# The last stage of a fused graph and FFN kernel: one group's steps spread over three rounds, with the packed candidates in two separate batches

### What does this kernel compute?

```python
def blk_fn(xx):
    t = jnp.max(xx[:, None, :] + Wt[None, :, :], axis=-1) + bt
    z = t[:, :, None]
    cvx = jnp.max(z * sl_cvx[None] + of_cvx[None], axis=-1)
    ccv = jnp.min(z * sl_ccv[None] + of_ccv[None], axis=-1)
    return s * cvx + (1.0 - s) * ccv
trop = jax.lax.map(blk_fn, xb).reshape(T, FFN)
classical = jax.nn.gelu(xf @ Wc + bc, approximate=False)
g = jax.nn.sigmoid(xf @ Wg + bg)
fused = g * trop + (1.0 - g) * classical
out = fused @ Wd + bd
```

### Which lines change?

The order of the candidates in an iteration becomes tiles 0 and 1 of group g, packed batch 0 of group g-1, tile 2 of g, packed batch 1 of g-1, tile 3 of g, then the merges of g-1. Hinge steps, functions and output are those of group g-2, so the loop has two more iterations than groups. T, top, rest and YE get two copies, xna three. The first four candidates of the next group's tile 0 are issued between the turns of Z. The copy of `taken` moves to ScalarE, the operation on `OPEN` to the end of the stage for all groups at once, and the bias `bd` is added by a bf16 matmul of three rows in place of a f32 one of one row.

```diff
-        T = [carve_ex(NH) for _ in range(G4)]
+        T = [[carve_ex(NH) for _ in range(G4)], [m1_f[:, j * NH:(j + 1) * NH] for j in range(G4)]]
...
-                pe.matmul(BOUT[:, :], ones[0:1, :], bdrow[:, :], start=True, stop=False, skip_group_check=True)
+                pe.matmul(BOUT[:, :], onesb[0:3, :], bdrows[:, :, :].rearrange("p j d -> p (j d)"), start=True, stop=False, skip_group_check=True)
...
+        def batches(g):
+            order = [("T", g, 0), ("T", g, 1), ("S", g - 1, 0), ("T", g, 2), ("S", g - 1, 1), ("T", g, 3)]
+            return [b for b in order if 0 <= b[1] < NG]
...
 TensorE
+                    if g >= 1 and g <= NG:
+                        if at == ("T0", 3):
+                            slot_numbers(g - 1)
+                        elif at == ("T0", 7):
+                            slot_rows(g - 1)
+                        elif at == ("T1", 0):
+                            slots_turned(g - 1)
+                        elif at == ("T1", 3):
+                            pe.wait_ge(bm_read, (g - 1) * FILLS + F_XT)
+                            turn_onehots(("S", g - 1, 0))
...
+                    if 1 <= g <= NG:
+                        merges(g - 1)
+                        x_turned(g - 1)
+                        for j in range(G4):
+                            turn_z(g - 1, j)
+                            if ("T", g + 1, 0) in NUMBER:
+                                candidate(("T", g + 1, 0), j)
...
 ScalarE
+                    slots = 1 <= g <= NG
+                    if g >= 2:
+                        act.wait_ge(z_ready, (g - 1) * G4)
+                    lines(0, 0, 2)
+                    onehots(("T", g, 1))
+                    lines(0, 2, ENTRIES)
                     if g >= 1:
+                        normalised(g + 1)
                     functions(0)
+                    if slots:
+                        act.wait_ge(bm_filled, (g - 1) * FILLS + F_ROWS + 1)
+                        act.copy(YO, BM[:, 0:YW])
+                        act.copy(taken[:, 2 * (g - 1):2 * g], BM[:, P:YW]).then_inc(bm_read, 1)
+                    first(("T", g, 1))
+                    if slots:
+                        act.wait_ge(bm_filled, (g - 1) * FILLS + F_SLOTT + 1)
+                        act.copy(slotT, BM[:, :]).then_inc(bm_read, 1)
+                    lines(1, 0, 4)
+                    if slots:
+                        onehots(("S", g - 1, 0))
+                    else:
+                        onehots(("T", g, 2))
+                    lines(1, 4, ENTRIES)
                     functions(1)
+                    if slots:
+                        first(("S", g - 1, 0))
+                        onehots(("T", g, 2))
...
                         for j in range(G4):
-                            act.wait_ge(z_turned, g * G4 + j + 1)
+                            act.wait_ge(z_turned, (g - 1) * G4 + j + 1)
                             act.copy(Zall.rearrange("p (c t n) -> p c t n", c=NC, t=G4)[:, :, j, :],
                                      BZ[j][:, :].rearrange("p (c n) -> p c n", c=NC)).then_inc(z_ready, 1)
-                        if g < NG - 1:
-                            first(g + 1, 0)
+                            if j == 0:
+                                first(("T", g + 1, 0))
...
 VectorE
+                STEPS_AT = {("T0", 4): (0, 0), ("T0", 6): (0, 1), ("T1", 5): (0, 2), ("T1", 7): (0, 3), ("S0", 3): (1, 0),
+                            ("S0", 5): (1, 1), ("T2", 4): (1, 2), ("T2", 6): (1, 3), ("S1", 3): (2, 0), ("S1", 5): (2, 1),
+                            ("T3", 2): (2, 2), ("T3", 4): (2, 3), ("T3", 6): (3, 0)}
+                SELECT_AT = {"S0": 0, "T2": 1, "S1": 2, "T3": 3}
...
+                    if slots:
+                        open_tokens(g - 1)
+                    for name in ("T0", "T1", "S0", "T2", "S1", "T3"):
+                        b = (name[0], g if name[0] == "T" else g - 1, int(name[1]))
+                        for k in range(8):
+                            if b in NUMBER and (k >= 1 or b not in FIRST):
+                                maximum(b, k)
+                            if (name, k) in STEPS_AT:
+                                step(g, *STEPS_AT[name, k])
+                            if slots and (name, k) == ("T0", 5):
+                                slots_of(g - 1)
+                            if slots and (name, k) == ("T1", 2):
+                                slot_candidates(g - 1, 0)
+                            if slots and (name, k) == ("T1", 4):
+                                slot_candidates(g - 1, 1)
+                            if name in SELECT_AT and k < SELECT_PARTS:
+                                select(g + 1, SELECT_AT[name], k)
+                            if (name, k) == ("S0", 1):
+                                finish(g - 3)
+                        if b in NUMBER and name[0] == "T":
+                            lowest(g, b[2])
                     step(g, 3, 1)
...
-                    dve.tensor_copy(taken, YO[:, P:P + 2])
...
-                    dve.scalar_tensor_tensor(OPEN[:, g:g + 1], resto[:, 0:1], taken[:, 1:2], taken[:, 0:1],
-                                             ALU.is_gt, ALU.mult)
```

More of the change, by code:

```diff
@@ L144, in build @@
         WgT = carve(3 * P)
-        b3, b3sum = carve(4 * P)[0:3, :], carve(4 * P)[0:3, :]
-        b3p = [carve(2 * P).bitcast(BF16)[0:3, :] for _ in range(3)]
+        b3, b3sum = carve(5 * P)[0:3, :], carve(5 * P)[0:3, :]
+        b3p = [carve(5 * P // 2).bitcast(BF16)[0:3, :] for _ in range(3)]
         third = carve(3)[0:3, :]
@@ L1113, in build @@
         slotT = carve(G4 * P)
-        xna, xT4 = [carve(GW) for _ in range(2)], carve(GW)
+        xna, xT4 = [m1_f[:, (G4 + i) * GW:(G4 + i + 1) * GW] for i in range(3)], carve(GW)
         OHD = carve(8 * P // 2).bitcast(BF16)
@@ L1121, in build @@
         outs = carve(GW)
-        top = [carve(8) for _ in range(G4)]
+        top = [[carve(8) for _ in range(G4)] for _ in range(2)]
         topo = carve(R2)
-        rest = carve(8 * G4)
-        resto = carve(8)
-        taken = carve(2)
+        rest = [carve(8 * G4) for _ in range(2)]
+        resto = carve(8 * NG)
+        taken = carve(2 * NG)
         index = carve(8).bitcast(U32)
@@ L1167, in build, with after @@
         ENTRIES, STEPS = HINGES + 1, HINGES - 1
-        GATE_AFTER, GELU_AFTER = [2, 10, 18, 38], [3, 11, 19, 40]
-        OPEN_KNOWN, ROWS_TURNED = 30.5, 31.5
-        OUT_AFTER, LAST_OUT_AFTER = [24, 36, 46], 9
         F_SLOT, F_ROWS, F_SLOTT, F_XT = 0, 1, 2, 3
+        def batches(g):
+            order = [("T", g, 0), ("T", g, 1), ("S", g - 1, 0), ("T", g, 2), ("S", g - 1, 1), ("T", g, 3)]
+            return [b for b in order if 0 <= b[1] < NG]
+        NUMBER, UNIT, FIRST, MERGE = {}, {}, {}, {}
+        units = 0
+        for g in range(NG + 1):
+            for b in batches(g):
+                NUMBER[b], UNIT[b] = len(NUMBER), units
+                units += 8
+                if b[0] == "T" or b[2] == 0:
+                    FIRST[b] = len(FIRST)
+            if g >= 1:
+                MERGE[g - 1] = units
+                units += G4
+        BATCH = list(NUMBER)
+        HAND = [("T", 0, j) for j in range(G4)]
+        for g in range(NG + 1):
+            HAND += [b for b in [("S", g - 1, r) for r in range(2)] + [("T", g + 1, j) for j in range(G4)] if b in NUMBER]
+        HANDED = {b: n for n, b in enumerate(HAND)}
+        def after(b):
+            n = NUMBER[b] + 1
+            return BATCH[n] if n < len(BATCH) else None
         BZ = [BFN[0], BFN[1], BM, BFN[0]]
@@ L1215, in _, with turn_onehots @@
                 candidates_of(0)
[L1216 to L1224, removed]
-                    if g < NG - 1:
-                        candidates_of(g + 1)
-                    if g >= 1:
-                        close(m0 + 2, 2)
-                        close(m0 + 3, 3)
+                for g in range(NG + 2):
+                    m0 = (g - 2) * NC
+                    if g >= 2:
+                        pair(m0)
+                        if g >= 3:
+                            close(m0 - 1)
+                        pair(m0 + 1)
+                    if g + 1 < NG:
+                        candidates_of(g + 1)
+                    if g >= 2:
+                        close(m0)
+                        pair(m0 + 2)
+                        close(m0 + 1)
+                        pair(m0 + 3)
+                        close(m0 + 2)
+                close(NG * NC - 1)
             @block.tensor
             def _(pe):
-                def turn_onehots(q):
-                    pe.wait_ge(index_ready, q + 1)
+                def turn_onehots(b):
+                    q, n = NUMBER[b], HANDED[b]
+                    pe.wait_ge(index_ready, n + 1)
                     wait(pe, oh_differed, q)
@@ L1249, in out_matmuls @@
                     out_of(pe, g, c, out_made, [(G[m % 2], Wd[:, c, :])]).then_inc(out_summed, 1)
[L1251 to L1293, removed]
```

(156 more changed lines are left out.)

237 lines of the change are left out of this document (92 added, 145 removed).

### Where does the old version spend its time?

How to read it: one execution, slowest core, us unless ns; L and a number is a source line. 1 busy time by engine, 2 the same in 40 slices (tenths; PEclk the granted TensorE clock), 3 DMA queues, 4 the chain that set the end, 5 groups by cost and what they waited for, 6 DMA issues and landing times. The chain is left out here.

```text
span 1889.8 us, 23994 instructions
## 1 busy us (share of the span) xinstructions
PE 1467.8 (78%) x7009; PEld 846.6 (45%) x7089; DVE 1338.9 (71%) x2995; ACT 963.3 (51%) x1438; POOL 394.0 (21%) x316
## 2 busy tenths in 40 slices
PE   1792999999979677868769778687687787876873
PEld 1571565666647333434434334344344343443432
DVE  5587544444437777787787887887887878878864
ACT  1660223333337327557466466574664665756734
POOL 1000000000001002232332232332322313323224
PEclk9795999999989889889889898898898998988986
DMA  6110000000000000000000000000000000000000
GB/s 160 45 44 1 1 0 0 0 0 0 0 1 0 1 1 1 1 6 6 1 6 3 4 6 1 6 6 1 7 6 1 6 1 6 6 1 6 6 1 12
DMA packets 27422, 17.11 MB, mean 9 GB/s; under 512 B 3243, under 2 KB 25020, under 8 KB 27324
## 3 DMA queue, kind: packets, MB, share of 16 engines
q1 hardware_dynamic: 25212, 11.75, 2.3%
q10 hardware_dynamic: 2112, 4.19, 0.8%
HBM read 11.74 MB, written 4.19 MB: 8 GB/s over the span
## 5 line engine op out<-in xcount | busy, mean ns | idle before, releaser
L1275 PE MATMUL ps<-WP,work 128*128 128x512 bf16 x2224 | 568.9, 396 | 124.7 <-ACT work L1363 117.5
L1519 DVE SCALAR_TENSOR_TENSOR EX<-ps,work,EX 128x512 f32<-128x512 f32 x512 | 382.9, 748 | 136.0 <-PE ps L1275 94.0
L1275 PEld LDWEIGHTS ps<-WP,work 128*128 128x128 bf16 x2304 | 221.1, 101 | 417.1 <-ACT work L1363 138.1
L817 ACT ACTIVATE work<-ps,c,sc 128x512 f32<-128x512 f32 x128 | 99.7, 779 | 246.6 <-PE ps L773 246.4
L1519 DVE SCALAR_TENSOR_TENSOR work<-ps,work 128x512 f32<-128x512 f32 x240 | 180.0, 750 | 56.9 <-PE ps L1275 40.6
L842 DVE SCALAR_TENSOR_TENSOR work<-ps,nc,WB 128x512 f32<-128x512 f32 x128 | 95.9, 750 | 153.7 <-PE ps L778 150.9
L1207 POOL TENSOR_TENSOR work<-work 128x512 f32<-128x512 f32 x64 | 82.3, 1286 | 508.8 <-DVE work L1532 508.8
L785 PEld LDWEIGHTS ps<-Wo,work 128*128 128x128 f32 x1024 | 132.9, 191 | 61.0 <-issue 46.2
L1410 ACT ACTIVATE EX<-EX,HO,HW 128x512 f32<-128x512 f32 x192 | 143.3, 803 | 0.0
L785 PE MATMUL ps<-Wo,work 128*128 128x128 f32 x1024 | 136.4, 277 | 4.1 <-DVE work L842 4.1
L778 PE MATMUL ps<-work,W 128*128 128x512 f32 x256 | 133.1, 602 | 1.3
(11 more groups left out here) (290 smaller groups left out, 2174.3 us busy)
## 6 DMA issues: line engine op xcount, KB each, us to landing
work<-in_adj_dram SPq DMA_DIRECT2D x16, 256.0 KB, 2.7
out_dram<-work SPq DMA_DIRECT2D x16, 256.0 KB, 2.3
W<-in_L_ffn_W_dram SPq DMA_DIRECT2D x2, 512.0 KB
Wo<-in_L_ffn_Wo_dram SPq DMA_DIRECT2D x1, 512.0 KB
WtS<-in_L_ffn_Wt_dram SPq DMA_DIRECT2D x1, 256.0 KB
Wc<-in_L_ffn_Wc_dram SPq DMA_DIRECT2D x1, 256.0 KB
Wg<-in_L_ffn_Wg_dram SPq DMA_DIRECT2D x1, 256.0 KB
Wd<-in_L_ffn_Wd_dram SPq DMA_DIRECT2D x1, 256.0 KB
```

What stands on the lines that cost most here:

```text
L817: act.activation(h1[e % 2], PS[1 + e % 2][:, :], ACT.Relu, bias=c1[:, e:e + 1], scale=sc1[:, e:e + 1]).then_inc(h1_ready, 1)
L1275: last = pe.matmul(PS[u % CB4][:, :], OHT[q % 2][:, k * P:(k + 1) * P], WP[:, part, :], start=(part == 0), stop=(part == 2))
L1519: dve.scalar_tensor_tensor(dst, PS[u % CB4][:, :], bound, dst, ALU.add, ALU.max).then_inc(cand_used, 1 if second_of is None else 2)
```

### How fast was the old version?

| what | value |
|---|---|
| median of 3 runs | 1891.95 us |
| profiled execution, its own time | 1891.7 us |
| span of the profile | 1889.8 us |
| TensorE matmuls, busy | 1467.8 us (78%) |
| VectorE, busy | 1338.9 us (71%) |
| ScalarE, busy | 963.3 us (51%) |
| GpSimd, busy | 394.0 us (21%) |
| `maximum`, L1519, both forms | 382.9 + 180.0 us |
| three matmuls of a candidate, L1275 | 568.9 us |

### What did the forecast say?

VectorE, an in-order queue with holes, was taken as the bound. Start and end rounds plus 14 full rounds of 70 us gave 1140 us against 1231, 91 less: 1801, put at 1808 us allowing for new waits, range 1768 to 1868.

### What happened to the run time?

Change in run time: -5.5%.

| what | before | after |
|---|---|---|
| median | 1892.2 us (1889.56 to 1892.57, 4 runs) | 1787.92 us (1786.59 to 1789.56, 4 runs) |
| ratio | | 0.9452, 95% interval 0.944 to 0.9464 |
| span of the profile | 1889.8 us | 1787.6 us |
| VectorE busy | 1338.9 us (71%) | 1328.6 us (74%) |
| TensorE matmuls busy | 1467.8 us (78%) | 1449.3 us (81%) |

The kernel is 104 us faster. The work of VectorE is nearly the same; it is packed more closely.

The account below looks back on a forecast made before the run.

Parts of the forecast that it names:

- 62 us of own time in 75.1 us: VectorE in one four-tile group: about 62 us its own work, about 11.7 us waiting for candidates, 1.2 us before `taken`'s copy.
- a floor of 60 and some 10 us of waits: Full round after the change: floor about 60 us, plus some 10 us of short one-hot and first-maximum waits, 70 us estimated.
- the fuller pipeline: Stage after the change: first round 28 us, round without steps 50, 14 full rounds of 70, packed round 41, tail 41.
- the copy of `taken` and the operation on `OPEN`: Taken off VectorE in each group: 0.92 us for the copy, about 1 us for the `OPEN` operation.
- the 2.32 us after the merges: At group hand-over, the next maximum comes 2.32 us late; next group's first candidates and ScalarE start would overtake Z's copies.
- strongest way to end slower: ScalarE's queue: first maxima about 2.5 us late, six times a round; round about 78 us, total about 1912; slower 0.09.

### Why was the prediction right, and which terms of it were off?

The main cause of the measured 104 us is that the chain of dependent steps between a group's tiles and its packed candidates (open tokens, slot numbers, slot rows, lists, one-hots) no longer keeps VectorE and TensorE waiting: it now runs under 14 maxima of the next group's tiles 0 and 1. Over 14 full rounds a round fell from 75.0 to 68.3 us. Of these 6.7 us, 4.0 are waits of VectorE in the chain, ahead of the packed maxima (3.5 us a round before, 0.7 now) and ahead of the copy of `taken` (1.2 us before, none now); 0.9 are waits of the other maxima, and 1.8 are VectorE's other time. With one link of the chain exposed again in the new order (the packed lists and their one-hots after tile 1 rather than within it) the kernel took 1837.0 us: 49 us were lost again, and a wait of 4.46 us stood at the first packed maximum, with the clock at 0.50 in it. That hole is longer than the one in the old order, so the 49 us show that the time depends on the link being hidden and are not a share of the 104. The other links were not exposed one by one. How much of the gain comes from the waits themselves, and how much from TensorE's clock, which in the old order fell to its lower level in the chain, stays open.

- The prediction said that VectorE, in an in-order list with holes, bounds the stage, with 62 us of own time in 75.1 us. The trace after agrees: VectorE's busy time is nearly the same (1328.6 against 1338.9 us), and the waits of its maxima went from 11.5 to 7.9 us a round over 14 rounds.
- It put a round at 70 us, with a floor of 60 and some 10 us of waits. Measured are 68.3 us: 7.9 of waits and 60.4 of the rest. So the floor was right to 0.4 us and the remaining waits were taken 2.1 us too large, together 24 us over 14 rounds. The predicted 1808 us was 20 us above the measured 1787.9, inside the range of 1768 to 1868. That it came so near is in part luck, as the ends of the stage were taken 8.6 us too small.
- It counted the fuller pipeline as 28, 50, 41 and 41 us for the first round, the round without steps, the packed round and the tail. Measured are 32.2, 50.9, 47.9 and 37.6: 168.6 us against 160. Before, the two ends took 104.2 us with 15 full rounds between them; now there are 14. The deeper pipeline costs nothing on the whole: its ends are 64.4 us longer, and the full round that falls away is 68.3. The packed round was taken too small the most; there no tiles lie over the chain, and its first packed maximum waited 5.50 us for ScalarE.
- It took the copy of `taken` and the operation on `OPEN` off VectorE's own time at 1.9 us a group. This term was mis-sized. Moved alone in the old order they gave nothing (1891.3 us, ratio 0.9996); put back in the new order they cost 12.6 us, 0.8 a round. In the old order VectorE waited for TensorE right behind them.
- It named the 2.32 us after the merges as one of the holes that the early start would close. The hole was mostly moved: a wait of 2.84 us stands before the fifth candidate of tile 0, as TensorE waits there for all of Z and for the one-hots of the next tile. With the early start undone the kernel took 1802.4 us, so it is worth 14.5 us, 0.9 a round.
- Its strongest way to end slower, ScalarE giving the first maxima late six times a round, did not come in the full rounds: in 400 us the maxima waited 0.5 us for ScalarE by the profile.
- It said nothing of TensorE's clock. In the old order a wait of 5.66 us was followed by a granted clock of 0.50 (1.2 GHz of 2.4) through the chain; in the new one the clock is 0.98 on average over the full rounds, against 0.89. With TensorE kept busy by idle matmuls in the old order this average rose to 0.94 and the time fell to 1881.1 us, by 11 us. That is no bound on the clock's share, since the lower clock was in part only moved: in 14 rounds the packed maxima waited 29.3 us in place of 48.4, but the other maxima 134.9 in place of 113.1, and the 14 rounds together took 1048.0 us in place of 1049.7. The one full round of that run in which the clock stayed at 1.00 took 72.0 us, against 74.2 for the same round before and 75.0 on average. An estimate from this one round is that 2.2 to 3.0 of the 6.7 us a round go through the clock, 31 to 42 us over 14 rounds. So a term that the prediction did not have may hold a good part of the gain that it put down to waits. The Trainium skill, "TensorE: Matmul & The Clock Gate", section "HAM oscillation", describes this pattern, a wait in each turn of a loop after which the next work starts cold. By that rule, the trace agrees: the stretch at 0.50 stands right behind the longest wait, 5.66 us.
- Placing a tile between the two packed batches is not a cause: with both directly behind one another the kernel took 1790.7 us, ratio 0.9466 (0.945 to 0.9482), beside 0.9452 (0.944 to 0.9464).

The parts named, 49, 14.5, 12.6 and 11 us, come from different starting orders; they are not shares of the 104 us and need not add up.

### What carries over to other kernels?

Where several engines pass a short chain of small dependent steps around between two large blocks of work, count the whole chain and place independent work of the next block inside it: here the chain grew from 14.1 to 25.5 us and the round became 7 us shorter. Moving an operation off the busiest engine paid here only where the next thing that engine did was nearly ready: read the wait behind the operation, and not its duration alone. When an experiment is meant to restore TensorE's clock, read the clock round by round before the total: here the low stretch only moved in most rounds, and the total alone made the clock look worth 11 us. A deeper pipeline should be priced by its ends as well, since a full round falls away in exchange.

### What did the runs show of the hardware?

Steps of VectorE that read and write SBUF alone became longer in the new kernel: the hinge steps, which read the tile `HS` (128x512, f32), took 1004 ns on average in one group where they took 836 before, while the maxima, which have a PSUM operand, took 743 to 746 ns against 748 to 750. Two of the long ones and the GpSimd operations beside them, timeline of VectorE:

```profile
1209.26 1.81 DVE L1616 SCALAR_TENSOR_TENSOR work<-work,HS 128x512 f32<-128x512 f32 x1
...
1223.30 1.55 DVE L1616 SCALAR_TENSOR_TENSOR work<-EX,HS,work 128x512 f32<-128x512 f32 x1
```

Timeline of GpSimd:

```profile
1209.25 1.26 POOL L1237 TENSOR_TENSOR work<-work 128x512 f32<-128x512 f32 x1
...
1223.03 1.27 POOL L1237 TENSOR_TENSOR work<-work 128x512 f32<-128x512 f32 x1
```

Each long step starts when a GpSimd operation has just started or is running. They take 1.07 and 0.81 us more than the 0.74 us of the others; the GpSimd operation had 1.25 and 1.00 us left to run. The Trainium skill, "SBUF — State Buffer", section "SBUF: two separate sides", says that VectorE and GpSimd share a port pair as an exclusive lock, which a VectorE operation with two SBUF inputs also contends for, against a GpSimd operation that reads SBUF. By that rule, the trace agrees, on these two steps. From the means of the two groups of steps (1004 and 896 ns against 836 and 883, 128 of each) this is 23 us more of VectorE's time in the whole stage. Whether that costs the same in the end was not tried, nor whether the lock explains all of it.
